# Hypergraph block: the incidence turned by transposing transfers, with parts of VectorE's and GpSimd's orders changed

### What does this kernel compute?

```python
def hypergraph_conv(x, adj, W, b):
    H = (adj != 0).astype(x.dtype)
    w = adj.reshape(N, -1)[:, :C]                 # the first row of adj
    xw = jnp.einsum('ncd,hd->nch', x, W)
    Dn = jnp.einsum('nce,ne->nc', H, w);  Dn = jnp.where(Dn > 0, 1.0 / Dn, 0.0)
    Be = H.sum(axis=1);                   Be = jnp.where(Be > 0, 1.0 / Be, 0.0)
    m = Be[:, :, None] * jnp.einsum('nce,nch->neh', H, xw)
    return Dn[:, :, None] * jnp.einsum('nce,neh->nch', H, m) + b

h = jax.nn.relu(hypergraph_conv(x, adj, W1, b1))
h = layer_norm(h, gamma, beta)
y = hypergraph_conv(h, adj, W2, b2) + x
out = layernorm(x + y)
```

### What was edited?

The incidence of every group from the third on is turned by four transposing transfers, SBUF to SBUF, issued by SyncE, in place of TensorE's transposes into `ps_adj` and ScalarE's copy out of it; `inc_bf` gets two halves. SyncE issues them behind the two transfers that spread the previous group's D^-1; VectorE's D^-1 waits for what they read and overwrite. ScalarE widens the third group's H^T from the SBUF tile (`widen_inc_t`). In VectorE's loop the rest of v's first half stands ahead of the inverses; in its first iteration the fourth group's incidence stands earlier, and the second half of h's rests later. GpSimd takes the power for h's scale ahead of both additions of x and b2, instead of between them. In the last iteration the squares are turned and reduced by VectorE as in all others, instead of being summed by products with a column of ones, and one pair of variances stands later.

```diff
-        inc_bf = sb("inc_bf", [P, G4, P], BF16)
+        inc_bf = sb("inc_bf", [P, 2, G4, P], BF16)
         group_w = sb("group_w", [P, 3 * G4], BF16)
         safe = sb("safe", [P, 2 * G4])
 ...
         ps_y = ctx.enter_context(nc.psum_tensor("ps_y", [P, 512], F32))
         ps_adj = ctx.enter_context(nc.psum_tensor("ps_adj", [P, 512], F32))
-        last_q = ps_adj[:, 0:G4]
         first_rows_in = sem("first_rows_in")
 ...
         d_rows_out = sem("d_rows_out")
         d_all_in = [sem(f"d_all_in{p}") for p in range(2)]
+        inc_t_in = [sem(f"inc_t_in{p}") for p in range(2)]
         ones_ready = sem("ones_ready")
 ...
             return not (isinstance(k, int) and grp(k, off) < 3)
+        def by_dma(k, off):
+
+            return not (isinstance(k, int) and grp(k, off) < 2)
+
+        def wait_inc_t(eng, k, off):
+            if by_dma(k, off):
+                wait(eng, inc_t_in[off % 2], 16 * G4 * (k + off // 2))
+            else:
+                wait(eng, inc_t_ready, grp(k, off) + 1)
+
         def whole(k, off, i):
 ...
             return z_sb[:, :]
-        def sums_of_squares(k, off):
+        def turned_squares(k, off):
+
             if isinstance(k, int) and grp(k, off) == GROUPS - 1:
-                return last_q
-            return q_sum
+                return ps_adj[:, :].rearrange("p (j i) -> p j i", i=P)
+            return ps_v[:, :, 512 - P:512]
         def mixed_rows(k, off, q):
 ...
                 sp.dma_start(d_inv_all[:, p], d_inv_rows[p].rearrange("i j -> (i j)").partition_broadcast(P)
                              ).then_inc(d_all_in[p], 16)
+
+            def turn_incidence(k, off):
+
+                p = off % 2
+                for j in range(G4):
+                    sp.dma_start(inc_t_bf[:, p, j], inc_bf[:, p, j], transpose=True).then_inc(inc_t_in[p], 16)
             def store(k, off):
 ...
             def iteration(k, off, first, last):
                 g = grp(k, off)
-                if exists(k, off + 4):
+                if first:
+
+                    for ahead in (2, 3):
+                        load_adj(k, ahead + 2)
+                        turn_incidence(k, ahead)
+                elif exists(k, off + 4) and not (isinstance(k, int) and g == 1):
                     load_adj(k, off + 4)
                 if not (isinstance(k, int) and k == 0):
 ...
                 if exists(k, off + 2):
                     spread_d_inv(k, off + 2)
+                    if exists(k, off + 3) and not first:
+                        turn_incidence(k, off + 3)
                     wait(sp, u_done, DB * (g + 1))
                     wait(sp, xb_ready, 2 * (g + 1))
 ...
             def weigh_high(k, off):
                 g, p = grp(k, off), off % 2
-                wait(pool, inc_t_ready, g + 1)
+                wait_inc_t(pool, k, off)
                 wait(pool, s_done, g - 1)
                 nc.gpsimd.tensor_tensor(edge_inc[:, p, 0], inc_t_bf[:, p],
 ...
                     last_iteration(k, off)
                     return
+                h_scale(k, off - 1, (0, 1))
                 residual(k, off, 0)
-                h_scale(k, off - 1, (0, 1))
                 residual(k, off, 1)
                 if isinstance(k, int) and grp(k, off) == 1:
 ...
                 wait(act, s_done, g - 1)
                 last = nc.scalar.activation(inc_t_bf[:, p], turned_inc(k, off)[:, 0:256].bitcast(BF16), ACT.Copy)
-                if isinstance(k, int) and g == 0:
+                if g == 0:
                     last.then_inc(first_inc_ready, 1)
-                if not in_parts(k, off):
-                    last = nc.scalar.activation(whole(k, off, 0), turned_inc(k, off)[:, 0:256].bitcast(BF16), ACT.Copy)
+                last = nc.scalar.activation(whole(k, off, 0), turned_inc(k, off)[:, 0:256].bitcast(BF16), ACT.Copy)
                 last.then_inc(inc_t_ready, 1)
+
+            def widen_inc_t(k, off):
+                wait_inc_t(act, k, off)
+                nc.scalar.activation(whole(k, off, 0), inc_t_bf[:, off % 2], ACT.Copy).then_inc(inc_t_ready, 1)
             def at_high(k, off):
 ...
             def weigh_edges(k, off):
                 g, p = grp(k, off), off % 2
-                wait(act, inc_t_ready, g + 1)
+                wait_inc_t(act, k, off)
                 wait(act, s_done, g - 1)
                 if in_parts(k, off):
 ...
                                                         scale=inv_rest[:, part - 1, j:j + 1])
                 else:
+                    act.wait_ge(inc_t_ready, g + 1)
                     wait(act, inv_ready, g + 1)
                     for j in range(G4):
 ...
                     nc.scalar.activation(w2_hi[:, 2 * i:2 * i + 2, 0:d_in], ps_v[:, 2 + i], ACT.Copy
                                          ).then_inc(w2_hi_ready, 1)
-                copy_inc_t(k, off + 2)
                 h_high(k, off, 1)
                 square(k, off, 0)
 ...
                 for db in range(DB):
                     u_high(k, off + 1, db)
-                copy_inc_t(k, off + 3)
+                widen_inc_t(k, off + 2)
                 weigh_edges(k, off + 2)
                 at_high(k, off + 1)
 ...
                 square(k, off, 1)
                 u_high(k, off + 1, 0)
-                if exists(k, off + 3):
-                    copy_inc_t(k, off + 3)
                 u_high(k, off + 1, 1)
                 if exists(k, off + 2):
 ...
                 g, p = grp(k, off), off % 2
                 wait(dve, adj_in[p], loads(k, off))
-                wait(dve, inc_turned, g)
-                wait(dve, sums_done, g)
-                nc.vector.tensor_scalar(inc_bf[:, :, :], adj_sb[:, p], 0.0, None, ALU.not_equal
+                if by_dma(k, off - 2):
+                    wait_inc_t(dve, k, off - 2)
+                else:
+                    wait(dve, inc_turned, g - 1)
+                wait(dve, sums_done, g - 1)
+                nc.vector.tensor_scalar(inc_bf[:, p], adj_sb[:, p], 0.0, None, ALU.not_equal
                                         ).then_inc(inc_ready, 1)
 ...
                 nc.vector.reciprocal(inv[:, :], safe[:, :]).then_inc(inv_ready, 1)
                 wait(dve, inv_ready, g + 1)
+                if exists(k, off + 1) and not (isinstance(k, int) and g < 3):
+                    wait(dve, inc_ready, g + 2)
+                    wait(dve, s_done, g)
                 nc.vector.scalar_tensor_tensor(d_inv[:, off % 2], sums8[:, G4:2 * G4], 0.0, inv[:, G4:2 * G4],
                                                ALU.is_gt, ALU.mult).then_inc(d_inv_ready, 1)
 ...
                 g = grp(k, off)
                 wait(dve, sq_turned, g + 1)
-                nc.vector.tensor_reduce(q_sum, ps_v[:, :, 512 - P:512], AX.X, ALU.add).then_inc(q_summed, 1)
+                nc.vector.tensor_reduce(q_sum, turned_squares(k, off), AX.X, ALU.add).then_inc(q_summed, 1)
             def h_means(k, off, halves):
 ...
                 done = 2 * g + halves[-1] + 1
                 wait(dve, mean_sq_ready, done)
-                if exists(k, off + 1):
-                    wait(dve, q_summed, g + 1)
-                nc.vector.scalar_tensor_tensor(h_raw[:, cols], sums_of_squares(k, off)[:, cols], 1.0 / d_hid, mean_sq[:, cols],
+                wait(dve, q_summed, g + 1)
+                nc.vector.scalar_tensor_tensor(h_raw[:, cols], q_sum[:, cols], 1.0 / d_hid, mean_sq[:, cols],
                                                ALU.mult, ALU.add).then_inc(h_raw_ready, n)
                 wait(dve, h_raw_ready, done)
 ...
                 incidence(k, off + 2)
                 scale_at(k, off + 1)
+                incidence(k, off + 3)
                 h_low(k, off, 0)
                 dve.wait_ge(w2_hi_ready, 2)
 ...
                                             w2_hi[:, 2 * i:2 * i + 2, 0:d_in].bitcast(F32), ALU.subtract
                                             ).then_inc(w2_lo_ready, 1)
-                h_low(k, off, 1)
-                incidence(k, off + 3)
                 read_sums(k, off + 2)
                 inverses(k, off + 2)
+                h_low(k, off, 1)
                 beta_sums()
                 u_low(k, off + 1, 0)
 ...
                 z_rows(k, off - 1, 1)
                 z_shifts(k, off - 1, (0,))
+                sum_squares(k, off)
                 h_means(k, off, (0,))
                 h_variances(k, off, (0,))
                 z_moments(k, off - 1, 1)
-                z_variances(k, off - 1, 1)
                 h_means(k, off, (1,))
                 h_variances(k, off, (1,))
                 v_rows(k, off, 0)
                 v_rows(k, off, 1)
+                z_variances(k, off - 1, 1)
                 z_rows(k, off, 0)
                 z_shifts(k, off - 1, (1,))
 ...
                     read_sums(k, off + 2)
                 v_rows(k, off - 1, 1)
+                low_v(k, off - 1, 0)
                 if exists(k, off + 2):
                     inverses(k, off + 2)
-                low_v(k, off - 1, 0)
                 h_low(k, off, 0)
```

(32 more changed lines are left out.)

### Where does the old version spend its time?

One profiled execution on the slowest core, in us unless ns is written; L12 is line 12 of the kernel. 1 busy time (PEld: TensorE's weight loads), 2 busy tenths in 40 slices (PEclk: granted clock), 3 DMA queues, 4 the chain that ended last, 5 costly groups with the idle time before them and its releaser, 6 DMA issues. The chain is left out here.

```text
span 542.8 us, 14054 instructions
## 1 busy us (share of the span) xinstructions
PE 529.0 (97%) x4130; PEld 494.0 (91%) x4130; DVE 442.7 (82%) x1050; ACT 442.2 (81%) x816; POOL 443.7 (82%) x487
## 2 busy tenths in 40 slices
PE   8899999999999999999999999999999999999993
PEld 7699999999999999999999999999999999999982
DVE  4667898878889788889878889888888978878886
ACT  4848998888988888889888899888888988887751
POOL 4568888889888888988888988888988888888553
PEclk9989999999999999999999999999999999999998
DMA  8124343234243234244234444324424413323112
GB/s 251 55 79 100 97 118 79 78 114 116 78 116 100 63 108 116 77 116 113 57 101 116 100 93 116 86 71 114 116 77 116 98 65 109 97 74 85 40 39 79
DMA packets 60777, 51.86 MB, mean 96 GB/s; under 512 B 6484, under 2 KB 56408, under 8 KB 60760
## 3 DMA queue, kind: packets, MB, share of 16 engines
q1 hardware_dynamic: 60760, 51.65, 34.8%
HBM read 34.80 MB, written 16.84 MB: 95 GB/s over the span
## 5 line engine op out<-in xcount | busy, mean ns | idle before, releaser
L1122 PE MATMUL ps_v<-w_hi,h_hi 128*128 128x258 f32 x512 | 135.5, 286 | 0.0
L1122 PE MATMUL ps_v<-w_lo,h_hi 128*128 128x256 f32 x512 | 133.1, 283 | 0.0
L532 ACT ACTIVATE h_sb<-hid,b_col 128x512 f32<-128x512 f32 x128 | 87.3, 683 | 48.8 <-PE hid L1082 48.7
L423 POOL TENSOR_TENSOR sq_pair<-h_sq 128x512 f32<-128x512 f32 x63 | 98.6, 1584 | 32.2 <-ACT h_sq L545 32.2
L1122 PE MATMUL ps_v<-w_hi,h_lo 128*128 128x258 f32 x512 | 105.6, 288 | 0.0
L1082 PE MATMUL hid<-u_hi,w_hi 128*128 128x512 f32 x256 | 102.9, 402 | 0.0
L1082 PE MATMUL hid<-u_hi,w_lo 128*128 128x512 f32 x256 | 99.8, 390 | 0.0
L1122 PEld LDWEIGHTS ps_v<-w_hi,h_hi 128*128 128x128 f32 x512 | 98.2, 192 | 0.1
L1122 PEld LDWEIGHTS ps_v<-w_lo,h_hi 128*128 128x128 f32 x512 | 97.0, 189 | 0.0
L599 ACT ACTIVATE out_sb<-z_sb,z_shift,z_rstd 128x256 f32<-128x256 f32 x120 | 62.5, 590 | 36.9 <-DVE z_shift L817 36.9
L751 DVE TENSOR_TENSOR h_lo<-h_sb,h_hi 128x1024 fp32r<-128x1024 f32 x64 | 86.2, 1346 | 4.2 <-ACT h_hi L540 4.1
(11 more groups left out here) (142 smaller groups left out, 1123.5 us busy)
## 6 DMA issues: line engine op xcount, KB each, us to landing
x_sb<-in_x SPq DMA_DIRECT2D x32, 512.0 KB, 6.1
out<-out_sb SPq DMA_DIRECT2D x30, 512.0 KB, 2.9
adj_sb<-in_adj SPq DMA_DIRECT2D x32, 256.0 KB, 6.1
d_inv_all<-d_inv_rows SPq DMA_DIRECT2D x30, 256.0 KB, 5.2
w_rows<-in_L_gnn_W SPq DMA_DIRECT2D x2, 512.0 KB, 5.5
out<-out_sb SPq DMA_DIRECT2D x3, 256.0 KB, 2.1
d_inv_rows<-d_inv SPq DMA_DIRECT2D x30, 2.0 KB, 1.4
gamma_all<-in_L_gnn_gamma SPq DMA_DIRECT2D x1, 256.0 KB, 6.8
```

The costliest lines, as they stand in the source:

```text
L423: nc.gpsimd.tensor_tensor(sq_pair[:, i], h_sq[:, 2 * i], h_sq[:, 2 * i + 1], ALU.add).then_inc(pair_ready, 1)
L532: nc.scalar.activation(h_sb[:, hb], ps_hid[hb % 2][:, :], ACT.Relu, bias=b1_col[:, hb:hb + 1]).then_inc(h_ready, 1)
L1122: last = nc.tensor.matmul(ps_v[:, b, 0:n], h[:, hb, nodes_b], w[:, hb, 0:n], start=(piece == 0 and i == 0), stop=(piece == 2 and i == 1))
```

### How fast was the old version?

| | before |
|---|---|
| three runs, us | 542.86, 544.83, 546.72 |
| the profiled execution's own time, us | 544.63 |
| its span, us | 542.8 |
| TensorE matmul busy | 529.0 us, 97% |
| TensorE weight loads busy | 494.0 us, 91% |
| VectorE busy | 442.7 us, 82% |
| ScalarE busy | 442.2 us, 81% |
| GpSimd busy | 443.7 us, 82% |
| mean granted TensorE clock | 0.994 |
| transfers | 51.86 MB, mean 96 GB/s |

### What happened to the run time?

The edit cost 2.9% of the run time.

The changed kernel takes 560.59 us (median of 4 runs, 557.72 to 562.85) against 544.69 us: a ratio of 1.029, 95% interval 1.022 to 1.036. It is slower by 16 us; 537 us was forecast. The profiled span is 557.1 us, against 542.8.

The account below looks back on a forecast made before the run. TensorE, busy for the whole steady state, was taken to set the pace. From 544.8 us, less 6.7 for transposes and 1.5 at the start, plus 0.2 at the end, came 536.8; 537 us was predicted, range 532 to 546 us.

Parts of the forecast that it names:

- TensorE's transposes: In TensorE's steady state, taking out four bf16 transposes a group gives back 0.20 to 0.28 us, about 6.7 us over 28.
- the rest of v's first half: In VectorE's loop, putting it ahead of the inverses ends no wait of TensorE; no time was counted for it.
- neither ends a wait: ScalarE's lost copy and GpSimd's earlier power end no wait of TensorE; no gain was counted for either.
- The start: TensorE's waits of 1.8 and 0.7 us go, h's later rests cost 1 us again: net gain 1.5 us.
- The end: A 0.7 us reduction comes in on VectorE and two small operations move off the way: +0.2 us.
- The danger that was named: Transposing transfers run one after another, sums 1 us late in 28 periods: 565 us; slower by over 1% had chance 0.15.

### Why was the prediction wrong?

**The main cause of the slower time is the rest of v's first half (`v_lo`, what its high part leaves), put ahead of the inverses in VectorE's loop.** With that one move undone and all else of the change kept, the kernel took 539.4 us where the whole change took 560.6. The prediction passed over it: it held that the move ended no wait of TensorE and so cost nothing. In the kernel before TensorE was indeed busy throughout the steady state, but VectorE and GpSimd run in a ring beside it. GpSimd's list of a period begins with VectorE's reciprocal, and VectorE's next round begins only when GpSimd's power at the end of that list has come. The power releases VectorE's shift for the last norm (`z_shift`). The rest of v takes 1.10 us in its new place, and the way from `z_shift` to the reciprocal grew from 5.30 us in the 539.4 us kernel to 6.51 us. The other part of the ring gave back only 0.4 us of it, though the rest of v had left it. The reciprocal came later, so GpSimd's weighing of the edges, which in the 539.4 us kernel falls beside v's second rest (1.33 us there, 0.69 in the change), fell on the second half of h's rests, which took 2.07 us in place of 1.24. The period became 16.58 us, where TensorE's own work was done in 15.86. 28 periods of the difference are 20 us. That undoing the move gives this back is measured; how the 0.7 us of a period are made up is read from the traces. The transfers are not needed for a loss: with only the two loop orders moved in the kernel before, it took 553.2 us.

**That lateness is enough.** With VectorE's order as it was in the 539.4 us kernel, and only GpSimd made to start late on the inverses, the time was 559.0 us. The experiment made the start later by more than the change does (0.73 us after TensorE's u began, where the change has 0.50 us before), and the weighing then stood behind the second half of h's rests (1.23 us) instead of beside it. So it shows that lateness of GpSimd by itself costs as much, not that each tenth of the change's loss came by the same way.

**TensorE's new wait is on the path, and no run took away its cause by itself.** After the change TensorE waits 14.4 us for the second half of h's rests, an operation that GpSimd's weighing of the edges holds up to 2.07 us. Two kernels brought it back to 1.22 us with v's rest still ahead, and took 570.0 and 562.4 us. Both did the weighing behind that operation instead. Up to the end of the operation VectorE's round became 0.84 us shorter (10.29 against 11.13 us in the second kernel), and from there on 0.94 us longer (6.42 against 5.48), since the power that VectorE waits for came later. So the weighing costs about as much on either side of the operation. That the hold-up costs nothing is not shown; by the traces it lies on the path that lost the time.

**TensorE's transposes: right, in size too.** They were forecast at 0.20 to 0.28 us a group. With GpSimd's power ahead in both kernels, the period is 16.09 us with the transposes and 15.86 us without: 0.23 us. But the gain needs VectorE and GpSimd to follow. With the transfers and both old orders the period was 16.18 us and the time 547.6 us, slower than before; the transfers also put a wait ahead of VectorE's D^-1, 0.40 us behind the reciprocal where it was 0.24.

**GpSimd's power ahead of both additions: "neither ends a wait" was half right.** Moved alone, in the kernel before, it gave 545.5 us, no change. Beside the transfers, where the period was 16.18 us and TensorE's own work took 15.86, it was worth 547.6 - 539.4 = 8.2 us. With the rest of v ahead too it was a loss: with the power alone put back in the changed kernel the time was 555.7 us against 560.6. The additions then come later and hold up v's first rest, 1.12 us for 0.69. So of the 16 us some 4 to 5 hang on both moves together.

**The start: mis-sized.** A net gain of 1.5 us was forecast for TensorE's two waits there. They went, but it then waited 2.9 us for the first transposed tiles and 1.0 us for h's rests, and the fourth group's u came 0.9 us later than before (58.62 against 57.72). The first four transfers were issued from 19.45 us on at 1.25 us each, and the sums that need them began at 25.63. With v's rest back the fourth group's u stood at 57.72, as before: no gain there either.

**The end: small, as forecast, with the other sign.** A loss of 0.2 us was forecast; from the last group's u to the end it is 34.3 us against 34.6.

**The danger that was named did not come.** The transposing transfers were to be late by 1 us in each period for 565 us. In the steady state they were never late: issued over 4.92 us, and the last of them landed 1.9 us before the sums on average over 20 periods, 0.3 us in the closest. That the slow time is near 565 us is chance; it came by another way. The Trainium skill, page "VectorE: DVE Perf Modes", section "The three transpose paths", gives 390 ns for a 128x128 bf16 transpose on TensorE and 1309 ns by DMA. This trace has 1.23 us from one transposing transfer's issue to the next, 2.4 us to landing, and on TensorE four cost 0.23 us of the period together; the measured numbers decide here.

### What carries over to other kernels?

An engine that is 97% busy is not a licence to reorder the others: look for rings in which two other engines wait for each other once a period, and add up both parts. Before an operation is moved ahead of one that another engine starts its list with, its duration is to be set against the time that the ring has to spare: 1.1 us moved into this one made each period 0.7 us longer. And work taken off the busy engine pays only as far as the ring can follow. An operation that the busy engine waits for may be held up by work that has to be done somewhere: when that work is moved to test it, see where it lands, and whether it makes as much of the round longer there.

### What did the runs show of the hardware?

A small operation of GpSimd can take as long as what VectorE does beside it: the subtraction of 128x4 elements took 0.20 us by itself and 1.25 us beside `h_lo` (207.97 to 209.22, with `h_lo` from 207.94 to 209.17); the other way round, `h_lo` took 2.07 us when `edge_inc` was under way, and ended 1.1 us after that. The Trainium skill, page "SBUF — State Buffer", section "SBUF: two separate sides", calls the ports that the two engines share "an exclusive lock, not a bandwidth split", for a VectorE operation with two inputs in SBUF against a GpSimd one that reads SBUF; the trace agrees, with these numbers. So a change of order of 1 us changes which operations are stretched: `edge_inc` means 1.54 us in the changed kernel and 1.08 us with v's rest back.
